# Reordering the stage between attention and the routed experts, and the loop over the routed tiles

### What does this kernel compute?

```python
x = x + cross_attention(_layernorm(x), ctx, ctx, pos, mask, Wq, Wk, Wv, Wo)
x = x + ffn(_layernorm(x), ...)
# ffn, on xt of 1024 x 512:
logits = xt @ router_w + router_b
scores = jax.nn.softmax(logits, axis=-1) + router_bias
g = scores.reshape(T, GROUPS, E // GROUPS)
_, gidx = jax.lax.top_k(g.max(axis=-1), LIM)          # 2 of 4 groups
masked = jnp.where(keep[:, :, None], g, -jnp.inf).reshape(T, E)
_, idx = jax.lax.top_k(masked, K)                      # 2 of 16 experts
h = jax.nn.silu(xt @ w1 + b1) * (xt @ w2 + b2)         # each expert, inner size 128
y = y + ge[:, None] * (h @ w3 + b3)
z = jax.nn.silu(xt @ sw1 + sb1) * (xt @ sw2 + sb2) @ sw3 + sb3   # shared, inner size 256
```

### What does the change do?

In the last head, the four early tiles are normalised by ScalarE instead of VectorE, with a scale and a shift that GpSimd works out. Tiles 4 and 5, tile 6 and tile 7 get their standard deviations separately. The router's weights become the stationary operand: its logits come out with experts in partitions, are copied by ScalarE and turned by TensorE. The router stands ahead of all but half a product of the shared expert. ScalarE's Exp of the routing stands ahead of its shared-expert work. In the tile loop, Silu of a tile stands ahead of the copy of the next tile's rows, and the experts' numbers are read into registers all at once ahead of the loop. The weights of the eleventh expert and of those after it wait for gathers. Some PSUM banks are given out anew (left out below).

```diff
 
                 else:
                     link(engine.tensor_scalar(t, t, 1.5, None, ALU.add))
                     ins = engine.tensor_tensor(y, y, t, ALU.mult)
-                if i < 2:
+                if i < 2 or shift:
                     link(ins)
+            if shift:
+                link(engine.tensor_tensor(t, mean_var[:, cols, 0], y, ALU.mult))
+                ins = engine.tensor_scalar(v, t, -1.0, None, ALU.mult)
...
             for b in range(B):
-                sp.wait_ge(normed_ready, B + b + 1)
+                if b < TPH:
+                    sp.wait_ge(normed_first, b + 1)
+                else:
...
             sp.wait_ge(h2_ready, 4)
-            sp.wait_ge(logits_ready, 2)
+            sp.wait_ge(logits_ready, 3)
             for e in range(EARLY_EXPERTS, NE):
+                t = e - EARLY_EXPERTS - 1
+                if t >= RING_X - 1:
+                    sp.wait_ge(x_gathered[t % RING_X], t // RING_X * 16 + 16)
                 routed_weights(e)
...
-            def shared_inner(e, h, a):
-
-                if h == 0 and a == 0:
+            def shared_inner(e, h, a, first=0, end=C):
+
+                if h == 0 and a == 0 and first == 0:
                     pe.wait_ge(ew_split, e * 2 + 2)
-                for c in range(C):
+                for c in range(first, end):
                     ins = product(shared_bank(e, h, a)[:, :], ew_hi[:, ew_slot(e) + a, c, :], ew_lo[:, ew_slot(e) + a, c, :],
                                   act_hi[:, c, half(h)], act_lo[:, c, half(h)], c == 0, c == C - 1)
-                ins.then_inc((h1_ready, h2_ready)[a], 1)
+                if end == C:
+                    ins.then_inc((h1_ready, h2_ready)[a], 1)
...
-                if b >= B - 2:
-                    pe.wait_ge(shared_added, b - B + 3)
+                if b in (0, 2, 4):
+                    pe.wait_ge(h_done, (2, 3, 4)[b // 2])
+                if b == 6:
+                    pe.wait_ge(bias_split, 1)
+                if b == 7:
+                    pe.wait_ge(shared_added, 1)
                 for e in range(2):
                     ins = product(out_bank(b)[:, :], h_hi[:, e, tile_cols(b)], h_lo[:, e, tile_cols(b)],
                                   ew3_half(wkv_hi, e), ew3_half(wkv_lo, e), e == 0, e == 1)
                 ins.then_inc(shared_ready, 1)
 
-            def router(h):
-
-                for b in range(h * TPH, (h + 1) * TPH):
-                    for c in range(C):
-                        ins = product(bank[6][:, b * NE:(b + 1) * NE], act_hi[:, c, tile_cols(b)], act_lo[:, c, tile_cols(b)],
-                                      rw_hi[:, c, :], rw_lo[:, c, :], c == 0, c == C - 1)
+            def router(dst, cols):
+
+                for c in range(C):
+                    ins = product(dst, rw_hi[:, c, :], rw_lo[:, c, :], act_hi[:, c, cols], act_lo[:, c, cols], c == 0, c == C - 1)
                 ins.then_inc(logits_ready, 1)
 
+            def turn_logits(tiles):
+
+                for b in tiles:
+                    ins = pe.transpose(bank[4][:, b * NE:(b + 1) * NE], logits_t[:, tile_cols(b)], ident[0:NE, 0:NE])
+                ins.then_inc(logits_turned, 1)
...
                 if t < 2:
-                    pe.wait_ge(shared_added, (4, 7)[t])
+                    pe.wait_ge(shared_added, (5, 6)[t])
                 else:
...
                     if last and s == TURN_STEP:
 
                         for b in range(TPH):
-                            pe.wait_ge(normed_ready, B + b + 1)
+                            pe.wait_ge(normed_first, b + 1)
                             turn_tile(normed(b), 2 * B + b)
                     if last and s == INNER_STEP:
                         pe.wait_ge(turned_split, split_before(2 * B + TPH))
-                        shared_inner(0, 0, 0)
+                        shared_inner(0, 0, 0, 0, 2)
...
-            shared_inner(0, 0, 1)
+            for b in range(TPH, TPH + 2):
+                pe.wait_ge(normed_ready, B + b - TPH + 1)
+                turn_tile(normed(b), 2 * B + b)
             pe.wait_ge(rw_split, 1)
             pe.wait_ge(out_added, G * B - 1)
-            router(0)
-            shared_inner(1, 0, 0)
-            for b in range(TPH, B):
-                pe.wait_ge(normed_ready, B + b + 1)
+            router(bank[6][0:NE, :], half(0))
+            for b in range(TPH + 2, B):
+                pe.wait_ge(normed_ready, B + b - TPH + 1)
                 turn_tile(normed(b), 2 * B + b)
-            shared_inner(1, 0, 1)
+            shared_inner(0, 0, 0, 2, C)
+            pe.wait_ge(turned_split, split_before(3 * B - 1))
+            router(bank[7][0:NE, 0:3 * P], slice(HALF, HALF + 3 * P))
+            pe.wait_ge(logits_copied, 1)
             pe.wait_ge(turned_split, split_before(3 * B))
-            router(1)
-            for e in range(2):
-                for a in range(2):
-                    shared_inner(e, 1, a)
+            router(bank[6][0:NE, 0:P], slice(HALF + 3 * P, T))
+            pe.wait_ge(logits_copied, 2)
+            turn_logits(range(B - 1))
+            pe.wait_ge(logits_copied, 3)
+            turn_logits(range(B - 1, B))
+            shared_inner(0, 0, 1)
+            for a in range(2):
+                shared_inner(1, 0, a)
+            for a in range(2):
+                shared_inner(0, 1, a)
+            pe.wait_ge(h_done, 1)
+            shared_inner(1, 1, 0)
             rank_members()
-            pe.wait_ge(h_done, 2)
+            shared_inner(1, 1, 1)
+            turn_biases()
             for b in range(TPH):
-                if b == 3:
-                    pe.wait_ge(h_done, 4)
                 shared_out(b)
-            turn_biases()
             fill_table()
-            pe.wait_ge(logits_read, 1)
             for b in range(TPH, B):
                 shared_out(b)
 
             pe.wait_ge(tiles_known, 1)
             pe.wait_ge(bias_split, 1)
+            expert_of = nc.values_load_multi_w_load_instructions(expert_i[0:1, 0:TILES], engines=[mybir.EngineType.PE],
+                                                                 min_val=0, max_val=NE - 1)[1]
             turn_rows(0)
-            e_before = None
             for t in range(TILES):
-                e = pe.value_load(expert_i[0:1, t:t + 1], min_val=0, max_val=NE - 1)
-                tile_inner(t, e)
+                tile_inner(t, expert_of[t])
                 if t + 1 < TILES:
                     turn_rows(t + 1)
                 if t > 0:
-                    tile_outer(t - 1, e_before)
+                    tile_outer(t - 1, expert_of[t - 1])
                 turn_h(t)
                 if t in (1, 2):
                     turn_gates(t - 1)
                 if t in range(4, 4 + B):
                     out_biases(t - 4)
-                e_before = e
-            tile_outer(TILES - 1, e_before)
+            tile_outer(TILES - 1, expert_of[TILES - 1])
...
+            def logits_out(i, src, cols):
+
+                act.wait_ge(logits_ready, i + 1)
+                nc.scalar.copy(logits_t[:, cols], src).then_inc(logits_copied, 1)
...
+                    if last and s in (NORM_STEP, NORM_STEP + 1):
+                        act.wait_ge(rstd_ready, 3)
+                        for b in range((s - NORM_STEP) * 2, (s - NORM_STEP) * 2 + 2):
+                            nc.scalar.activation(normed(b), acc[:, b, :], ACT.Identity, bias=var_eps[:, b:b + 1],
+                                                 scale=rstd[:, b:b + 1]).then_inc(normed_first, 1)
...
-            shared_inner(0, 0)
-            for b in range(TPH, B):
+            for b in range(TPH, TPH + 2):
                 turn_hi(2 * B + b, act_hi[:, :, tile_cols(b)])
-            shared_inner(1, 0)
+            logits_out(0, bank[6][0:NE, :], half(0))
+            for b in range(TPH + 2, B):
+                turn_hi(2 * B + b, act_hi[:, :, tile_cols(b)])
+            logits_out(1, bank[7][0:NE, 0:3 * P], slice(HALF, HALF + 3 * P))
+            logits_out(2, bank[6][0:NE, 0:P], slice(HALF + 3 * P, T))
             act.wait_ge(route_max, 1)
             nc.scalar.activation(r2, r1, ACT.Exp).then_inc(route_exp, 1)
+            shared_inner(0, 0)
+            shared_inner(1, 0)
             shared_inner(0, 1)
             shared_inner(1, 1)
...
             for t in range(TILES):
+                tile_silu(t)
                 if t + 1 < TILES:
                     rows_out(t + 1)
-                tile_silu(t)
                 if t > 0:
...
                     if last and s == STATS_STEP:
                         pool.wait_ge(stats_ready, 2 * (B + TPH))
-                        invert_std(nc.gpsimd, link, 0)
+                        invert_std(nc.gpsimd, link, slice(0, TPH), True)
                     if last and s in (7, 8):
                         expert_w3(s - 7)
+                    if last and s == 7:
+                        pool.wait_ge(stats_ready, 2 * (B + 6))
+                        invert_std(nc.gpsimd, link, slice(TPH, TPH + 2))
...
```

(105 more changed lines are left out.)

### What does the profiler show before the change?

How to read it: one execution, slowest core, us unless ns; L and a number is a source line. 1 busy time by engine, 2 the same in 40 slices (tenths; PEclk the granted TensorE clock), 3 DMA queues, 4 the chain that set the end, 5 groups by cost and what they waited for, 6 DMA issues and landing times.

```text
span 873.3 us, 11407 instructions
## 1 busy us (share of the span) xinstructions
PE 787.4 (90%) x3835; PEld 640.4 (73%) x3835; DVE 581.0 (67%) x976; ACT 309.8 (35%) x891; POOL 306.7 (35%) x294
## 2 busy tenths in 40 slices
PE   3889999999999999999999999999799988888880
PEld 3667887887888888788888888877688755555540
DVE  6879868887886987788688698779744722211115
ACT  2533425433433443443434244343423123232230
POOL 3454224234331532423433163242440224444420
PEclk9889999999999999999999999999987889999995
DMA  8200011010001101101000110100091743333328
GB/s 327 107 35 29 1 73 49 1 73 38 11 4 68 48 0 72 48 0 72 12 36 0 72 48 0 50 25 1 1 379 36 282 163 116 114 110 121 108 75 310
DMA packets 23493, 68.00 MB, mean 78 GB/s; under 512 B 5236, under 2 KB 5364, under 8 KB 21032
## 3 DMA queue, kind: packets, MB, share of 16 engines
q1 hardware_dynamic: 18504, 51.37, 16.1%
q0 software_dynamic: 4960, 16.26, 5.7%
HBM read 53.19 MB, written 14.42 MB: 77 GB/s over the span
## 4 chain that ended last, share of the span: by engine, by line
PE 70%; DVE 19%; issue 5%; ACT 3%; DMA 2%; DVEq 0%; POOL 0%; SPq 0%; ACTq 0%; POOLq 0%
PE bank_ps L536 16%; PE bank_ps L538 16%; PE bank_ps L537 16%; PE bank_ps L665 7%; PE bank_ps L714 4%; PE bank_ps L722 3%; DVE sb_probs L1275 2%; PE bank_ps L649 2%; ACT sb_probs L952 2%; DVE sb_rope_b L1246 2%; DVE sb_rope_b L1245 2%; DVE sb_rope_a L1244 1%; DVE sb_capped L1254 1%; DVE sb_q_t L1217 1%; PE bank_ps L662 1%
## 5 line engine op out<-in xcount | busy, mean ns | idle before, releaser
L952 ACT ACTIVATE sb_probs<-sb_capped,sb_neg_max 128x128 f32<-128x128 f32 x256 | 99.8, 391 | 96.5 <-DVE sb_neg_max L1259 96.5
L1074 POOL TENSOR_TENSOR sb_q_t<-sb_rope_a,sb_rope_b 128x512 f32<-128x512 f32 x64 | 82.4, 1288 | 122.1 <-DVE sb_rope_b L1246 122.1
L536 PE MATMUL bank_ps<-sb_act_hi,sb_wq_lo 128*128 128x512 f32 x288 | 119.7, 415 | 5.7 <-DVE sb_rope_b L1246 5.4
L538 PE MATMUL bank_ps<-sb_act_hi,sb_wq_hi 128*128 128x512 f32 x288 | 115.3, 400 | 0.0
L537 PE MATMUL bank_ps<-sb_act_lo,sb_wq_hi 128*128 128x512 f32 x288 | 115.0, 399 | 0.0
L536 PE MATMUL bank_ps<-sb_wo_hi,sb_o_lo 128*128 128x512 f32 x256 | 101.7, 397 | 2.2 <-DVE sb_o_lo L1287 2.2
L538 PE MATMUL bank_ps<-sb_wo_hi,sb_o_hi 128*128 128x512 f32 x256 | 99.8, 390 | 0.0
L537 PE MATMUL bank_ps<-sb_wo_lo,sb_o_hi 128*128 128x512 f32 x256 | 99.7, 390 | 0.0
L1041 POOL TENSOR_TENSOR sb_wq_lo<-sb_wq_raw,sb_wq_hi 128x512 fp32r<-128x512 f32 x36 | 46.6, 1298 | 110.8 <-ACT sb_wq_hi L871 103.0
L1316 DVE TENSOR_TENSOR sb_rope_a<-bank_ps,sb_rope_a 128x128 f32<-128x128 f32 x31 | 9.0, 292 | 106.4 <-ACT sb_rope_a L925 106.4
L960 ACT CAST sb_o_hi<-bank_ps 128x512 fp32r<-128x512 f32 x64 | 37.6, 588 | 116.3 <-PE bank_ps L538 116.3
(11 more groups left out here) (207 smaller groups left out, 1630.4 us busy)
## 6 DMA issues: line engine op xcount, KB each, us to landing
sb_wq_raw<-wq SPq DMA_DIRECT2D x8, 1024.0 KB, 4.9
sb_wo_raw<-wo SPq DMA_DIRECT2D x8, 1024.0 KB, 4.8
sb_w_all<-w SPq DMA_DIRECT2D x16, 512.0 KB, 7.6
sb_wkv_raw<-wkv SPq DMA_DIRECT2D x8, 512.0 KB, 5.6
sb_w_all<-w SPq DMA_DIRECT2D x16, 256.0 KB, 9.7
xn_d<-sb_q_t SPq DMA_DIRECT2D x16, 256.0 KB
sb_w_all<-y_d SPq DMA_DIRECT2D x8, 512.0 KB, 6.9
sb_acc<-x SPq DMA_DIRECT2D x2, 1024.0 KB, 9.1
```

The lines of the kernel that those rows point to most:

```text
L536: pe.matmul(out_ap, st_lo, mv_hi, start=first, stop=False)
L538: return pe.matmul(out_ap, st_hi, mv_hi, start=False, stop=last)
L952: ins = nc.scalar.activation(probs[:, s % 2, j, :], capped[:, s % 2, j, :], ACT.Exp, bias=neg_max[:, s % 2, j:j + 1], scale=1.0, accum_out ...
L1074: nc.gpsimd.tensor_tensor(dst, rope_a[:, part, :], rope_b[:, part, :], ALU.add).then_inc(roped, 1)
```

### How long did it take before?

| | |
|---|---|
| time, median of 3 runs | 874.54 us (874.15 to 877.02) |
| the profiled execution | 875.07 us, span 873.3 us, mean granted TensorE clock 0.962 |
| TensorE (PE) busy | 787.4 us (90%) |
| VectorE (DVE) busy | 581.0 us (67%) |
| ScalarE (ACT) busy | 309.8 us (35%) |
| GpSimd (POOL) busy | 306.7 us (35%) |
| the chain that ended last | PE 70%, DVE 19%, issue 5%, ACT 3%, DMA 2% of the span |

### What did the forecast say?

The prediction took the stage between attention and the routed tiles, and the 31-tile loop led by TensorE, to set the end. Its terms, 22 + 9 + 2.5 - 1 - 2 = 30.5 us less, gave 844 us, range 833 to 858 us.

### Faster or slower?

Run time went down by 3.8%.

The kernel after takes 841.49 us (841.05 to 842.25), against 874.35 us before; the ratio is 0.9623, with a 95% interval of 0.9596 to 0.965. The prediction was 844 us in a range of 833 to 858 us. The profiled execution's span is 839.2 us, 34.1 us shorter than that of before.

The account below looks back on a forecast made before the run.

Parts of the forecast that it names:

- The loop: Loop over 31 tiles: Silu first and numbers read ahead nearly close two TensorE holes, 0.74 us a tile, 22 us less.
- The reads ahead: Before the loop: reading 31 numbers costs at most 13 us, mostly inside the wait for the gather, so 2 us lost.
- The ranks: Stage before the tiles: logits turned about 12 us earlier, but six shared products precede rank_members, so ranks come 9 us earlier.
- The weights held back: First gather before the tiles: late weights are held back from the gathers, 2 to 3 us less.
- Normalising on ScalarE: End of attention: normalising the first half leaves VectorE (3.73 us), but ScalarE's Exp waits for GpSimd's inversion; 1 us lost.
- The way to a slower kernel: Reads cost 13 us, ScalarE's wait 5 us, GpSimd holds the loop at 4.64 us a tile: about 884 us.

### Why was the prediction right in its time, and which of its terms were not?

The main cause of the 33 us is the order of two instructions on ScalarE in the tile loop: Silu of a tile ahead of the copy of the next tile's rows. With the new stage and the expert numbers read in the loop, this order takes the kernel from 860.61 to 833.64 us, 27.0 us; with the numbers read ahead, as the change has it, from 858.03 to 841.49 us, 16.5 us. The stage ahead of the tiles, alone, takes it from 873.6 to 860.61 us, 13.0 us. Reading the 31 expert numbers ahead of the loop then gives 7.9 us back: 841.49 us with it, 833.64 us without it; 6.8 us of them show in the trace as TensorE's idle time ahead of the loop. 27.0 + 13.0 - 7.9 = 32.1 us is the whole difference from the 873.6 us that the kernel before took beside the runs with parts undone. Taken the other way round, the two edits of the loop alone gave 848.24 us, 25.4 us less than before, and the stage 6.8 us on top. The stage's two values lie 6.2 us apart. Some 4.3 us of that are not the diff's: in the profiled execution with the new loop and the old stage the ranks (TensorE's products that give each chosen row its place) started 4.3 us earlier than in that of before, though nothing ahead of them differs; the granted clock was 0.90 in place of 0.80 from 643.4 to 660.1 us. Some 1.7 us are the reads, which cost 5.1 us behind the old stage, where the wait for the first gather hid a part of them, and 6.8 us behind the new one.

The predicted 844 us came close because its errors cancelled: the loop gave 6.1 us and the ranks 3.5 us more than predicted and a loss of 1 us did not come, while the reads cost 4.8 us more and 2.5 us for held-back weights did not come. That the sum met the time so closely is luck.

- **The loop, 22 us predicted, 28.1 us in the traces (147.3 to 119.2).** The prediction took two holes of TensorE (idle times), 0.32 us before it turns h, the tile's inner result, and 0.42 us before the next tile, and closed both. A plain tile fell by 1.00 us (4.64 to 3.64), not 0.74; the eight tiles that also add biases fell by 0.77 us. A hole cost more than its idle time. In the chain that ended last these are the turn of h and the next tile's first matmul, of the kernel before and then of the kernel after:

```profile
775.16 0.33 PE bank_ps L674
...
775.90 0.35 PE bank_ps L662
```

```profile
749.85 0.11 PE bank_ps L693
749.96 0.31 PE bank_ps L681
```

  The turn of h took 0.33 us behind a hole and takes 0.11 us behind the matmul ahead of it, the next tile's first matmul 0.35 and now 0.31 us. These 0.26 us were missing. The Trainium skill, "TensorE: Matmul & The Clock Gate", section "Part 2: What happens when you issue a matmul", says that in a queue of matmuls the drain of one overlaps the fill of the next; the trace agrees, with those 0.33 and 0.11 us.
- **Which edit closed the holes.** The prediction gave each edit its own hole: Silu first the one before the turn of h, the reads ahead the one before the next tile. A late tile takes 4.65 us with neither, 4.18 us with the reads ahead alone, 3.72 us with Silu first alone and 3.64 us with both. With Silu first the read has nearly no price left: 0.08 us instead of 0.47 in such a tile, and nothing over all 31 tiles, as the first is quicker (118.5 us with the reads in the loop, 119.2 us with the reads ahead). The profile fits this reading: with Silu first the turn of h already stands in TensorE's queue while the matmuls ahead of it (the outer product of the tile before) run, so that the read behind it can be done while the array is busy; with Silu late the queue is empty when the read's turn comes. This is a reading: what the sequencer does in between, no row shows.
- **The reads ahead, 2 us of loss predicted, 6.8 us in the trace.** The prediction had up to 13 us for 31 reads and let most of it fall into the wait for the first gather. That step failed. Already in the kernel before TensorE stood idle only 1.30 us for that gather, with its outer products of the shared expert ahead of it, and in the new stage the wait was gone: with the reads back in the loop TensorE turned the first rows at 686.88 us with no idle time before. The reads stand alone on the path, 6.8 us for 31, about 0.22 us each. The idle time costs a little more: the first tile's eight matmuls took 3.7 us at the lower clock in the kernel after, and 1.9 us where no idle time stood before them.
- **The ranks, 9 us predicted, 12.5 us in the traces** (0.9 us of them arose ahead of the stage). That they hang on TensorE's work ahead of them, not on VectorE's routing, was right: the last sum of the routing was ready at 664.4 us and TensorE came to the ranks at 668.8. The step that was too small left the clock out. In the kernel before, the granted clock (the third number from the end) was 0.50 in the 5.3 us behind either half of the router, whose products move 16 columns each:

```profile
649.90:655.20 5.30, 5.30 (x14) 4.03 (x15) 0.00 (x0) 0.00 (x0) 3.76 (x13) 0.50 1.05 405
667.70:673.00 5.30, 5.30 (x14) 4.14 (x15) 4.24 (x16) 1.59 (x2) 0.00 (x0) 0.50 0.00 0
```

  With the router's old form at its new place the clock fell again, to 0.51 behind it, TensorE came to the ranks 9.7 us later, and the kernel took 850.42 us, 8.9 us more: in the new order of the lists, most of the 12.5 us is the router's form, its shorter work and the clock that stays up behind it. The new form at the router's old place was not tried.
- **The weights held back, 2 to 3 us predicted, nothing measured.** Without the holding back the kernel took 841.9 us. The prediction took the 6.60 us of the first gather on the chain of the kernel before for a price that stays; in the kernel after the gather lands under TensorE's other work and the reads, and is not on the chain.
- **Normalising on ScalarE, 1 us of loss predicted, none in the traces.** The mechanism is there: VectorE waits 6.19 us for the Exp of that step, where the steps around it wait 1.12 us, and saves the 3.73 us of normalising, so it loses some 1.3 us. But half a shared product left this stretch too: six matmuls stand in its place (636.10 to 637.60 us) where twelve stood (635.95 to 638.84), 1.4 us less. The end of attention took 27.5 us in place of 27.8.
- **The way to a slower kernel.** The prediction named GpSimd's gathers and scatters as what could bind the loop. They did not: GpSimd is busy 54.8 us of the loop's 119.2.

In a sum of the traces: the ranks 12.5 us earlier, 6.7 us lost again between them and the first row turn, which are the reads, 28.1 us in the loop and 0.2 us behind it make 34.1 us of span.

What stays open: which of the other parts of the stage (the tiles normalised one by one, Exp first, one shared product fewer ahead of the ranks) makes the rest of the stage's gain was not tried, and neither was how much of it differs from run to run with the granted clock. Whether holding the weights back pays when the numbers are read in the loop, where no reads cover the first gather, was not tried either.

### What carries over to other kernels?

In a loop where a lead engine waits on a chain through two others, first put the instruction that the chain waits for ahead of the one that has slack; here that was worth 27 us without the second remedy and made that one needless. Measure each of two remedies for the same wait without the other: reading the numbers ahead gave 2.6 us while Silu was late, and cost 7.9 us once Silu was first, because the price moved out of the loop to a place where nothing hid it. Where a short product can choose its stationary operand, count the matmuls and look at the granted clock behind them too.

### What did the runs show of the hardware that was not expected?

- With the router's old form in the new stage, the granted clock fell to the lower level (0.43 us for 512 columns in place of 0.23) in and behind a run of matmuls of 16 moving columns, with no idle time of TensorE in the profile: 7.70 of 7.70 us busy at a clock of 0.67 over 48 of them, and 5.20 of 5.20 us at 0.51 behind them. With the same router as 36 matmuls of 128 to 512 columns it stayed at 1.00.
- Reading a number into a TensorE register cost 0.22 us each in a row of 31 (6.8 us of idle time). In the loop a read cost 0.47 us in a late tile where TensorE stood idle at that point, and 0.08 us in the same tile once it had no idle time there.
